# Other steps for VectorE's weight parts and two norms in the last batch of a Perceiver block

**Profiler page.** How to read it: one execution, slowest core, us unless ns; L and a number is a source line. 1 busy time by engine, 2 the same in 40 slices (tenths; PEclk the granted TensorE clock), 3 DMA queues, 4 the chain that set the end, 5 groups by cost and what they waited for, 6 DMA issues and landing times.

```text
span 722.4 us, 18024 instructions
## 1 busy us (share of the span) xinstructions
PE 699.9 (97%) x7493; PEld 531.5 (74%) x7493; DVE 550.4 (76%) x903; ACT 478.1 (66%) x731; POOL 310.7 (43%) x117
## 2 busy tenths in 40 slices
PE   5999999999999999999999999989998999999997
PEld 3587888888888888888888888877766656654443
DVE  6757888778787887878787887879888887875552
ACT  4548878877887887788788778878857743112120
POOL 2007645755763575367337635753423454100000
PEclk9999999999999999999999999999999999999999
DMA  8533473446237444733643473364442121102301
GB/s 309 184 75 77 87 236 86 110 94 199 70 79 218 97 99 89 220 71 75 173 122 82 93 229 84 83 183 133 129 128 69 61 73 59 59 7 111 116 0 59
DMA packets 41183, 81.78 MB, mean 113 GB/s; under 512 B 21616, under 2 KB 21744, under 8 KB 39440
## 3 DMA queue, kind: packets, MB, share of 16 engines
q1 hardware_dynamic: 41104, 80.66, 40.2%
HBM read 38.38 MB, written 1.05 MB: 55 GB/s over the span
## 4 chain that ended last, share of the span: by engine, by line
PE 86%; DVE 8%; ACT 2%; DMA 1%; issue 1%; SPq 1%; POOL 1%; POOLq 0%
PE banks L329 68%; PE banks L1115 6%; PE banks L1144 6%; DVE tile_mx L1427 1%; PE banks L1123 1%; DVE probs L1439 1%; PE banks L1128 1%; PE banks L546 1%; DVE kv_mem L1420 1%; SPq L363 1%; DMA cst<-in_consts 1%; DMA kv_mem<-kst 1%; PE banks L466 1%; PE banks L529 1%; POOL wkv_lo L424 1%
## 5 line engine op out<-in xcount | busy, mean ns | idle before, releaser
L1052 POOL TENSOR_TENSOR pp<-probs,pp 124x1664 f16<-124x1664 f32 x63 | 210.9, 3348 | 269.7 <-ACT pp L1297 269.7
L329 PE MATMUL banks<-wkv_hi,ctx_hi 128*124 128x256 f16 (+1 forms) x624 | 171.8, 275 | 0.0
L329 PE MATMUL banks<-wkv_lo,ctx_hi 128*124 128x256 f16 (+1 forms) x624 | 170.1, 273 | 0.0
L329 PE MATMUL banks<-wkv_hi,ctx_lo 128*124 128x256 f16 (+1 forms) x624 | 170.1, 273 | 0.0
L1427 DVE TENSOR_REDUCE tile_mx<-banks 124x128 f32<-124x1664 f32 x64 | 120.9, 1890 | 48.0 <-PE banks L1115 48.0
L329 PE MATMUL banks<-ctx_hi,wkv_hi 128*128 128x403 f16 x384 | 128.6, 335 | 0.4 <-DVE q_all L1518 0.4
L329 PE MATMUL banks<-ctx_hi,wkv_lo 128*128 128x403 f16 x384 | 128.4, 334 | 0.0
L329 PE MATMUL banks<-ctx_lo,wkv_hi 128*128 128x403 f16 x384 | 128.4, 334 | 0.0
L1439 DVE TENSOR_TENSOR probs<-banks,mx_row 124x1664 f32<-124x1664 f32 x63 | 118.3, 1877 | 2.2 <-ACT mx_row L1288 1.6
L1301 ACT ACTIVATE probs<-probs 124x1664 f32<-124x1664 f32 x63 | 100.2, 1591 | 18.8 <-DVE probs L1439 18.6
L1297 ACT CAST pp<-probs 124x1664 f16<-124x1664 f32 x63 | 99.4, 1577 | 0.0
(11 more groups left out here) (176 smaller groups left out, 1037.7 us busy)
## 6 DMA issues: line engine op xcount, KB each, us to landing
ctx_raw<-in_ctxt SPq DMA_DIRECT2D x24, 806.0 KB, 6.9
kv_mem<-kst SPq DMA_DIRECT2D x192, 100.8 KB, 2.2
kv_mem<-zt_hi SPq DMA_DIRECT2D x128, 100.8 KB, 2.2
ctx_raw<-in_we SPq DMA_DIRECT2D x8, 1024.0 KB, 4.8
kv_mem<-zt_lo SPq DMA_DIRECT2D x64, 100.8 KB, 2.2
q<-q_all SPq DMA_DIRECT2D x96, 16.0 KB, 1.9
xs<-in_x SPq DMA_DIRECT2D x4, 256.0 KB, 4.2
kv_mem<-in_wq SPq DMA_DIRECT2D x4, 256.0 KB, 6.0
```

The costliest lines, as they stand in the source:

```text
L329: mm = nc.tensor.matmul(dst, (lh, ll)[a], (rh, rl)[b], start=first and i == 0, stop=last and i == n - 1)
L1052: nc.gpsimd.tensor_tensor(p_lo, pair_of(n), p_hi, ALU.subtract).then_inc(p_lo_ok, 1)
```

**Old kernel.**

- median of 3 runs: 723.69 us (723.6 to 725.58)
- profiled execution: its own time, its span: 724.53 us, 722.4 us
- TensorE matmul busy: 699.9 us, 97% of the span
- VectorE busy: 550.4 us, 76%
- ScalarE busy: 478.1 us, 66%
- GpSimd busy: 310.7 us, 43%
- granted TensorE clock: 1.00
- the chain that ended last: TensorE 86%, VectorE 8%, ScalarE 2%
- last batch of the cross attention: about 510 to 582 us of the span

**Task.**

```python
x = x + _L0_xattn_ref(_layernorm(x), ctx_768, Wq, bq, Wk, bk, Wv, bv, Wo, bo)
x = x + _L0_attn_ref(_layernorm(x), Wq2, bq2, Wk2, bk2, Wv2, bv2, Wo2, bo2)
x = x + _L0_ffn_ref(_layernorm(x), Wg, We, be)

def _L0_xattn_ref(x, context, ...):
    q, k, v = x @ Wq.T + bq, context @ Wk.T + bk, context @ Wv.T + bv   # 16 heads of 32
    attn = softmax(einsum('bihd,bjhd->bhij', q, k) * SCALE)
    return einsum('bhij,bjhd->bihd', attn, v).reshape(B, NQ, 512) @ Wo.T + bo

def _L0_attn_ref(x, ...):
    Q, K = elu(x @ Wq.T + bq) + 1, elu(x @ Wk.T + bk) + 1
    V = x @ Wv.T + bv
    KV = einsum('bshd,bshe->bhde', K, V)
    Z = 1.0 / (einsum('bshd,bhd->bsh', Q, K.sum(axis=1)) + 1e-6)
    return einsum('bshd,bhde,bsh->bshe', Q, KV, Z).reshape(b, s, 512) @ Wo.T + bo
```

**Modification.** The weight parts of the last batch are done in steps 1, 2, 4 and 5 and no longer in 0, 1, 2 and 4; which half of which weight comes first, second, third and fourth stays as it was. This moves ScalarE's high parts along with VectorE's low parts. The two norms (of row tiles 0 and 1) are taken from the end of step 2 into step 3: the first behind the maxima over the tiles, the second behind the reduction over the pair.

```diff
-        ORDER = [(B - 2, g) for g in (4, 5, 6, 7)] + [(B - 1, g) for g in (0, 1, 2, 4)]
+        ORDER = [(B - 2, g) for g in (4, 5, 6, 7)] + [(B - 1, g) for g in (1, 2, 4, 5)]
         WSTEPS = {at_step: divmod(i, 2) for i, at_step in enumerate(ORDER)}
...
                     if not last:
                         tile_maxima(dve, i * NP + (g + 2))
+                    if final and g == 3:
+                        norm_rows(dve, 0, TT, phi_k)
                     if final and g in (4, 5):
                         nc.vector.memset(v_aug[g - 4][:, :, P:P + 1], 1.0).then_inc(ones_ok, 1)
                     if not last:
                         pair_max(dve, i * NP + (g + 2))
+                    if final and g == 3:
+                        norm_rows(dve, 1, TT + 1, phi_k)
...
                     if (wb, g) in WSTEPS:
                         weight_lo_part(dve, *WSTEPS[wb, g])
-                    if final and g == 2:
-                        for t in range(2):
-                            norm_rows(dve, t, TT + t, phi_k)
                     if final and g in (5, 6):
                         feature(dve, g - 5, phi_k[:, g - 5, :])
```

**Outcome.** Run time stayed within half a per cent, up by 0.46%.

The changed kernel took 728.97 us (median of 7 runs, 727.07 to 730.18). The kernel before, run again beside it, took 725.58 us (median of 7, 723.6 to 726.69). The ratio is 1.0046, 95% interval 1.0032 to 1.006: the kernel became slower, by about 3.4 us. The profiled execution took 727.07 us, with a span of 724.9 us.

A forecast was written before the change was run, and what follows sets the result against it. In the last batch, what counts is which engine, VectorE, ScalarE or TensorE, holds each step. From 723.7 us, -0.65 - 0.4 + 1.13 = +0.1 us gave 723.8 us, range 722.9 to 724.9.

The forecast's parts named there:

- The step that failed: Step 3, last batch: first norm (0.5 us) falls into VectorE's 0.42 us wait for the transposed maxima, nearly free.
- The second norm: Step 3, last batch: stands ahead of the subtraction of the maxima, reached without pause, and takes 0.5 us back.
- Step 0: Last batch: without the weight part the maxima start 1.13 us earlier, but TensorE can give back only 0.65 us.
- Step 2: End of this step, last batch: the two norms hold up the next maxima by 0.91 us; TensorE waits 1.50 us.
- Step 5: Last batch: gets a weight part it did not have, in front of the last maxima; 1.13 us paid in full.
- the rival by which it would add 1 us: ScalarE's part doesn't fit, delays the row of maxima about 1 us; both gains vanish, 725.8 us; slower given 0.05.
- its second reason: For the full 1.13 us cost before the last maxima: the step before shows TensorE waiting 0.63 us for them.
- its remark that no product waits for a moved part: Last batch: the moved loads and products are not waited for, so no cost was counted for them.

**Why the prediction was wrong.**

The prediction was 723.8 us, no change to speak of: 0.65 us gained by freeing step 0 of its weight part, 0.4 us gained by moving the norms, 1.13 us lost in step 5. Measured was a slowdown of 0.46% (728.97 against 725.58 us, interval 0.32 to 0.6%). Of the 5.2 us between forecast and measurement, 1.9 us are not the change's: the forecast started from 723.69 us, and the kernel before took 725.58 us when it was run beside the change.

**The main cause.** The first of the two moved norms, a 128 x 512 `tensor_scalar` from SBUF to SBUF in float32, now starts on VectorE while GpSimd is in its 3.33 us subtraction of 124 x 1664 elements, and it took 3.35 us in place of 0.53 us. It ended 0.3 us behind GpSimd's instruction. With that one GpSimd instruction cut to 64 elements a partition (0.31 us) and the whole change otherwise in place, the norm took 0.53 us and the kernel 724.59 us against 724.96 us before, ratio 1.0001. With the norms moved and the weight parts left where they were, the kernel showed the same 3.35 us and a ratio of 1.0049; no load came in beside the norm there. The norm did not wait for its data either: GpSimd's two small instructions that make its factors had ended at 537.78 us, 6 us ahead. This agrees with the Trainium skill, page "SBUF — State Buffer", section "Who interferes with whom", by which VectorE and GpSimd share one pair of SBUF ports, `tensor_scalar` can run in a mode that needs it, and the one that comes second fully blocks until the first is through. No run here had the norm start ahead of GpSimd's instruction, so whether GpSimd would have waited then stays open.

**The step that failed.** The prediction said that the first norm (0.5 us) falls into VectorE's wait of 0.42 us for the transposed maxima and is nearly free. The 0.5 us was read from a place where GpSimd was idle; the length of the instruction depends on what runs beside it. GpSimd's long subtraction stood in the trace of before already, right behind that place, which ended at 543.79 us (timeline of GpSimd before):

```profile
544.33 3.34 POOL L1052 TENSOR_TENSOR pp<-probs,pp 124x1664 f16<-124x1664 f32 x1 [5.77 <-ACT pp L1297]
```

From the maxima of step 3 to the reduction over the pair it took 5.07 us after the change and 2.29 us before: 2.78 us more, where the prediction had about nothing.

**The second norm** was sized rightly: it stands in the chain ahead of the subtraction of the maxima and lengthened the way to it from 1.58 to 2.03 us, by 0.45 us (0.5 expected).

**A follow-up cost was not in the sum at all.** The late reduction left TensorE idle for 2.11 us, and its granted clock then fell to 0.52 of full from 548 to 551 us, that is from 2.4 to about 1.2 GHz, with key products starting 0.34 us apart in place of 0.17 us. The rest of step 3 became 0.93 us longer (5.81 against 4.88 us from the subtraction to the next maxima). With nine products repeated in that wait the clock stayed at 1.00 and step 3 was shorter by the same 0.93 us, at 727.14 us, ratio 1.0035. The Trainium skill, page "TensorE: Matmul & The Clock Gate", section "What's actually happening", has it that throttled is the default and that activity releases the throttle. The trace agrees in this place: 0.52 of full behind 0.63 us of work in 3 us, and 1.00 with the wait filled.

**Step 0** gave more than the 0.65 us that TensorE waited: the maxima two steps on started 0.87 us earlier (-1.13 us in step 0 and +0.26 us in step 1). The term was read too small. The idle time in brackets counts from the end of the product before, and such a product lasts 0.33 us while the next can start 0.17 us behind its start. From the start of the last product to the start of the transpose it took 0.99 us before (521.22 to 522.21) and takes 0.17 us after, 0.82 us less. Timelines of TensorE, the first line before, the other two after:

```profile
521.22 0.33 PE L329 MATMUL banks<-ctx_hi,wkv_lo 128*128 128x403 f16 x1
```

```profile
521.32 0.33 PE L329 MATMUL banks<-ctx_hi,wkv_lo 128*128 128x403 f16 x1
521.49 0.27 PE L1123 MATMUL banks<-cst,tile_mx 124*128 124x124 f32 x1
```

**Step 2** gave the 0.91 us that the two norms had held up the maxima, as read.

**Step 5** cost 1.14 us (1.13 forecast), and ScalarE's half of the part did fit: its copy of the row still waited 0.18 us for TensorE, so the rival by which it would add 1 us did not come true. VectorE did go into the last full maxima without idle time, as the forecast said. But its second reason, that TensorE waits 0.63 us for the same maxima, was read one step earlier: before, the trace lists no wait of TensorE for the last full maxima. And its remark that no product waits for a moved part missed one. The query products of step 6 need the last half weight, and after the change TensorE waited 0.86 us for its low part (timeline of TensorE after):

```profile
570.93 0.27 PE L329 MATMUL banks<-zt_hi,ctx_lo 128*128 128x256 f16 x1 [0.86 <-DVE ctx_lo L407]
...
573.25 0.32 PE L1123 MATMUL banks<-cst,tile_mx 124*128 124x124 f32 x1 [0.19 <-DVE tile_mx L1427]
```

The wait cost nothing more, because TensorE still waited 0.19 us for the late maxima behind it. So the right number was in part luck.

Moving the weight parts alone took 725.47 us, ratio 1.0003, as the two terms have it: -0.87 + 1.14 = +0.3 us.

The account of the trace: -0.87 - 0.91 + 2.78 + 0.45 + 0.93 + 1.14 = +3.5 us to the last full maxima (3.4 us between the medians), and nothing behind them takes it back before the last arithmetic.

The range failed with the step. A warning stood in the trace of before as well as in that of after: the same kind of instruction, a minimum over 128 x 512 in float32, takes 0.40 to 0.43 us in most places, and 1.17 and 1.22 us where GpSimd adds a bias to four row tiles. The timelines of VectorE and of GpSimd before show it:

```profile
597.53 1.17 DVE L734 TENSOR_SCALAR ctx_lo<-kv_mem 128x512 f32<-128x512 f32 x1
...
600.12 1.22 DVE L734 TENSOR_SCALAR ctx_lo<-kv_mem 128x512 f32<-128x512 f32 x1
```

```profile
595.92 5.13 POOL L437 TENSOR_TENSOR xs<-xs,kv_mem 128x512 f32<-128x512 f32 x4
```

Both minima start within those 5.13 us, and the second ends 0.29 us behind them, as the norm does behind the subtraction. GpSimd's single additions last about 1.3 us each, an estimate (5.13 / 4), so a minimum that waits for one of them waits less than the norm did. No run here tested the minima by themselves.

**What to carry to other kernels.**

Before you move a VectorE instruction into a gap, look at what GpSimd does in that gap: an instruction that takes 0.5 us alone took 3.35 us behind a 3.3 us GpSimd instruction, so a gap of VectorE is free for an instruction of that kind only if it is also a gap of GpSimd. Compare the shortest and the longest duration of one line or one kind of instruction in the trace; where they differ by a factor of two or more, find out what stood beside the long ones before using either in a sum. A new wait of two microseconds for a TensorE that is otherwise always busy can cost its clock too, here another 0.93 us. And before a piece of work is moved later, look for whoever reads its result: here TensorE waited 0.86 us for a moved weight part, which cost nothing more only because the maxima came later anyway.

**What the runs showed that was not expected.**

- The kind of VectorE instruction matters beside GpSimd. In the same trace the statistics of the same 128 x 512 float32 rows took 0.69 us in the middle of GpSimd's long subtraction (533.40 to 536.75 us), as long as at 528.98 us with GpSimd idle; the norm took 3.35 us in place of 0.53 us. Timeline of VectorE after:

```profile
528.98 0.69 DVE L305 BATCH_NORM_STATS2 stats<-xs 128x6 f32<-128x512 f32 x1
...
535.92 0.69 DVE L305 BATCH_NORM_STATS2 stats<-xs 128x6 f32<-128x512 f32 x1
```

- GpSimd's instruction was not lengthened by the norm that waited for it: 3.33 us after, 3.34 us before.
- A load coming in at 180 to 385 GB/s beside the norm did not slow it: 0.53 us with the short GpSimd instruction.
- Nine products more for TensorE in a wait made the kernel's step shorter, by 0.93 us, while the clock stayed at full.
- A wait of about 2 us doesn't always cost the clock. Ahead of the last batch TensorE waits for a load in all six traces. Before, it waited 2.05 us, and the granted clock stayed at 1.00 from 485 to 490 us; with the whole change and the short GpSimd instruction it waited 1.87 us, and the clock was at 0.66 in the same stretch. Timelines of TensorE, before and with the short instruction:

```profile
484.52 0.92 PE L1115 MATMUL banks<-q,kv_mem 96*128 96x64 f16 x26 [2.05 <-DMA kv_mem<-kst]
```

```profile
483.77 0.92 PE L1119 MATMUL banks<-q,kv_mem 96*128 96x64 f16 x26 [1.87 <-DMA kv_mem<-kst]
```

Executions of one kernel differ by such drops: of the 30 runs of the kernel before, 17 had a mean granted clock of 1.000 and a median of 724.0 us, and 13 had 0.998 or 0.999 and a median of 725.98 us. Where those 13 lost it, no trace shows. The distances from maxima to maxima begin behind this place, at about 510 us, so the account above doesn't contain it.
